# First-layer attention: scores made a second time with keys on partitions, the probabilities used without a transpose, and a new order of work

## The edit

The scores are made as before (queries on partitions), but only for the row maxima, which one reduction over all four banks takes. The maxima, laid out with the four heads of bank b in columns 32b to 32b+3 of a 128-column tile, are turned once by TensorE and copied by ScalarE. Then the masks go into the four banks again (turned masks), the scores are made a second time with keys on partitions, and a product of a constant of minus ones (`minus_head`) with the turned maxima subtracts each query's maximum. One exponential per bank then gives probabilities that stand the way the product with the values wants them. The row sums come from a product with ones (`ones_by_half`), already spread over the features, and ScalarE forms their reciprocal as exp(-ln(x)). The sums on VectorE, its reciprocal, the transposes of the probabilities and both copies out of PSUM are gone. All keys of `PLACES` are new, so every engine's order is; only those of TensorE are shown. Two constants are added to a packed input and a third mask to the masks.

```diff
--- before.py
+++ after.py
@@ -76,7 +76,7 @@
 PACKS = {
     "tok": [("w_tok", FC * E), ("cls", E), ("is_cls", TOK)],
     "l0": [("wqk0", KC * 2 * E), ("wv0", KC * E), ("wo0", KC * E), ("bqk0", 4), ("bv0", E), ("bo0", E),
-           ("headmask", 2),
+           ("headmask", 2), ("ones_by_half", 64), ("minus_head", 4 * TOK),
            ("wqk1", KC * 2 * E), ("wv1", KC * E), ("wo1", KC * E), ("bqk1", 4), ("bv1", E), ("bo1", E),
            ("rope_cos", E), ("rope_sin", 128)],
     "l0f": [("w_gate0", KC * NE0), ("b_gate0", NE0), ("w_exp0", KC * NE0 * E), ("b_exp0", E),
@@ -111,29 +111,30 @@
 
 PLACES = {
     "pe": {
-        "begin": (57, 76.4, 82.4, 100.2, 107.3),
-        "front": (-27.9, -16.9, -10.1, 7.1, 9.4, 9.6, 14, 24.9, 26.1, 26.1, 26.1, 29.3, 32.9, 42.1, 43.8, 49.8, 49.8,
-                  51.5, 60, 60, 60.7, 69.6, 70.4, 71, 73.6, 74.5),
-        "back": (-10.5, -10.2, -2.2, 1.1, 6.3, 12.1, 13.7, 18.1, 18.5, 19.1, 21.8, 22.9, 26.7, 27.5, 27.6, 32.1, 34,
-                 34, 34, 39.2, 48, 52.7, 58.3, 71.4, 73.3),
+        "begin": (43.2, 57.9, 57.9, 62.8, 82),
+        "front": (-1.1, 7.3, 10.6, 11.7, 15.5, 15.5, 17.2, 17.8, 18, 24.3, 24.3, 31.6, 32.1, 36.2, 36.3, 42.2, 42.2,
+                  43.8, 44.4, 49.5, 52.5, 52.5, 52.6, 52.8, 56, 56.9),
+        "back": (-27.6, -17.3, -9.8, -6.5, -4.1, 8.2, 10, 10.4, 14.9, 14.9, 16.1, 16.5, 25.2, 25.2, 26, 26, 26.2, 26.2,
+                 26.2, 34.3, 35, 37.5, 42.3, 46.4, 54.3),
     },
     "act": {
-        "begin": (85, 126.2),
-        "front": (-5.6, -5.4, 2.3, 11.2, 15.3, 17, 25.1, 27.1, 34.5, 39.5, 44.9, 46.1, 52.9, 52.9, 55, 62.8, 63.6, 64.6),
-        "back": (-12.2, 0.8, 10.3, 15, 15, 20.1, 20.1, 20.1, 20.1, 20.1, 22.8, 23.9, 23.9, 28.6, 31.2, 33.5, 33.9,
...
@@ -261,8 +262,8 @@
         ix = two("ix", [128, 8], U32)
         ixf = two("ixf", [128, 2])
         mxs, ssum, rsum = two("mxs", [128, 1]), two("ssum", [128, 1]), two("rsum", [128, 1])
-        mxh = two("mxh", [128, H0])
-        rden = two("rden", [128, H0])
+        mxh = two("score_max", [128, 128])
+        mT = two("score_maxT", [128, TOK])
         c0, c1, cw = two("c0", [128, 8]), two("c1", [128, 8]), two("cw", [128, 8])
         p12, rp = two("p12", [128, 1]), two("rp", [128, 1])
         rt, w2, t9, s1, vd, code = (two(n, [128, 4]) for n in ("rt", "w2", "t9", "s1", "vd", "code"))
@@ -302,7 +302,7 @@
         cleared = sem("rows_cleared")
         w_landed, shared_landed = sem("expert_weights_landed"), sem("shared_weights_landed")
         pool_ready = sem("pool_ready")
-        own_f = {e: sem(f"{e}_front_step") for e in ("dve", "pool")}
+        own_f = {e: sem(f"{e}_front_step") for e in ("dve", "act")}
         own_b = {e: sem(f"{e}_back_step") for e in ("dve", "act")}
 
         stats, rstd_ready, norm = (
@@ -466,36 +465,46 @@
                             pe.wait_ge(v_copied[k], nth(i, 0, 1, u))
                         mm(view(PS[u][:tk, b, :], 0, [TOK, 4], [1, tk]), identb[:, :tk],
                            view(masks[:], k * TOK, [0, 4], [1, tk]), start=True, stop=False)
+                    strips = [slice(32 * b, 32 * b + 32) for b in range(4)]
                     for c in range(KC):
                         for b in range(4):
-                            strip = slice(32 * b, 32 * b + 32)
                             last = mm(view(PS[u][:tk, b, :], 2 * c * TOK, [TOK, 2], [1, tk]),
-                                      qT[u][strip, c * TOK:c * TOK + tk],
-                                      view(kPT[u][strip], 2 * c * TOK, [TOK, 2], [1, tk]), start=False, stop=(c == KC - 1))
-                            if c == KC - 1:
-                                last.then_inc(scores, 1)
-                    for hf in (0, 1):
+                                      qT[u][strips[b], c * TOK:c * TOK + tk],
+                                      view(kPT[u][strips[b]], 2 * c * TOK, [TOK, 2], [1, tk]), start=False, stop=(c == KC - 1))
+                    last.then_inc(scores, 1)
+                    mask_turned = view(masks[:], 2 * k * TOK, [0, 4], [1, tk])
+                    yield
+                    pe.wait_ge(maxed, nth(i, k, 2, u))
+                    tp(PS[u][:, 3, 0:tk], mxh[u][:tk, :], C["turner"][:tk, :tk]).then_inc(max_turned, 1)
+                    for b in range(3):
+                        mm(view(PS[u][:tk, b, :], 0, [TOK, 4], [1, tk]), identb[:, :tk], mask_turned, start=True, stop=False)
+                    yield
+                    pe.wait_ge(max_copied, nth(i, k, 2, u))
+                    mm(view(PS[u][:tk, 3, :], 0, [TOK, 4], [1, tk]), identb[:, :tk], mask_turned, start=True, stop=False)
+                    for j in range(4):
+                        for b in range(4):
+                            mm(PS[u][:tk, b, j * TOK:j * TOK + tk], kPT[u][strips[b], j * TOK:j * TOK + tk],
+                               qT[u][strips[b], j // 2 * TOK:j // 2 * TOK + tk], start=False, stop=False)
+                    for j in range(4):
+                        for b in range(4):
+                            last = mm(PS[u][:tk, b, j * TOK:j * TOK + tk], C["minus_head"][strips[b], j * TOK:j * TOK + tk],
+                                      mT[u][strips[b], :tk], start=False, stop=(j == 3))
+                    last.then_inc(shifted, 1)
+                    for c in range(KC):
                         yield
-                        for hd in range(8 * hf, 8 * hf + 8):
-                            if hd % 4 == 0:
-                                pe.wait_ge(exped, nth(i, 4 * k + hd // 4, 8, u))
-                            last = tp(PS[u][:tk, hd // 4, (hd % 4) * TOK:(hd % 4) * TOK + tk],
-                                      dA[u][:tk, hd * TOK:hd * TOK + tk], C["turner"][:tk, :tk])
-                        last.then_inc(p_turned, 1)
-                    yield
-                    pe.wait_ge(pt_act, nth(i, k, 2, u))
-                    pe.wait_ge(rden_ready, nth(i, k, 2, u))
-                    for c in range(KC):
-                        last = tp(PS[u][:, 1, c * TOK:c * TOK + tk], rdx[u][:tk, c * 128:(c + 1) * 128], C["turner"][:tk, :tk])
-                    last.then_inc(rden_turned, 1)
-                    yield
-                    pe.wait_ge(pt_dve, nth(i, k, 2, u))
-                    for c in range(KC):
+                        pe.wait_ge(exped, nth(i, 4 * k + 2 * c + 1, 8, u))
+                        for half in (0, 1):
+                            for q in range(4):
+                                hd = 8 * c + 2 * q + half
+                                last = mm(PS[u][32 * q:32 * q + 32, 1, c * TOK:c * TOK + tk], C["ones_by_half"][:tk, half * 32:(half + 1) * 32],
+                                          dA[u][:tk, hd * TOK:hd * TOK + tk], start=(half == 0), stop=(half == 1))
+                        if c == KC - 1:
+                            last.then_inc(rden, 1)
                         for half in (0, 1):
                             for q in range(4):
                                 hd = 8 * c + 2 * q + half
                                 last = mm(PS[u][32 * q:32 * q + 32, 0, c * TOK:c * TOK + tk], vS[u][:tk, hd * 32:(hd + 1) * 32],
-                                          kPT[u][:tk, hd * TOK:hd * TOK + tk], start=(half == 0), stop=(half == 1))
+                                          dA[u][:tk, hd * TOK:hd * TOK + tk], start=(half == 0), stop=(half == 1))
                     last.then_inc(av, 1)
                     yield
                     pe.wait_ge(attended, nth(i, k, 2, u))
@@ -688,6 +697,7 @@
 
             def front(u, i):
                 tk = tokens(u, i)
+                own = Steps(act, own_f["act"])
                 for k in (0, 1):
                     if k == 1:
                         yield
@@ -695,21 +705,20 @@
                         yield
                         copy_turn(u, "f", nth(i, 1, TF, u), bank=0, to=2).then_inc(turn_copied["f"], 1)
                         yield from copy_q(u, tk, i, 1)
+                    yield
+                    act.wait_ge(max_turned, nth(i, k, 2, u))
+                    A(mT[u][:, :tk], PS[u][:, 3, 0:tk], ACT.Copy).then_inc(max_copied, 1)
                     for b in range(4):
-
                         yield
-                        act.wait_ge(maxed, nth(i, 4 * k + b, 8, u))
-                        for hd in range(4 * b, 4 * b + 4):
-                            last = A(dA[u][:tk, hd * TOK:hd * TOK + tk], PS[u][:tk, hd // 4, (hd % 4) * TOK:(hd % 4) * TOK + tk],
-                                     ACT.Exp, scale=float(D0) ** -0.5, bias=mxh[u][:tk, hd:hd + 1])
-                        last.then_inc(exped, 1)
-                    yield
-                    act.wait_ge(p_turned, nth(i, 2 * k, 4, u))
-                    turned_heads = [512, 2], [TOK, 4], [1, tk]
-                    A(view(kPT[u][:tk], 0, [4 * TOK, 2], [TOK, 4], [1, tk]), view(PS[u][:tk, 0, :], 0, *turned_heads), ACT.Copy).then_inc(pt_act, 1)
-                    yield
```

(77 more changed lines are left out.)

## The computation

```python
# k = 0
qkv = einsum('bsi,oi->bso', x, W_qkv) + b_qkv
logits = einsum('bhqd,bhkd->bhqk', q, k) * scale
attn = softmax(logits, axis=-1)
values = einsum('bhqk,bhkd->bhqd', attn, v)
out = einsum('bsd,od->bso', values, W_out) + b_out
# k = 1: the same on rotated queries and keys, with
scores = where(causal, scores, -inf)
```

## The kernel as it stood

| | |
|---|---|
| measured, three runs | 1047.91, 1050.39, 1051.59 us; median 1050.39 |
| the profiled execution | 1052.24 us, its span 1050.4 us |
| TensorE matmul (PE) busy | 843.8 us, 80% |
| weight load (PEld) busy | 585.2 us, 56% |
| VectorE (DVE) busy | 650.1 us, 62% |
| ScalarE (ACT) busy | 359.1 us, 34% |
| GpSimd (POOL) busy | 276.7 us, 26% |
| mean granted clock of TensorE | 0.887 |

### Its profile

The page is one execution under the profiler, slowest core; times in us unless marked ns, Lnnn a source line. Parts: engine busy times, 40 slices in busy tenths (PEclk is TensorE's granted clock), DMA queues, the critical chain, the costliest instruction groups (busy, mean ns, idle before and its releaser), DMA issues. The chain is left out here.

```text
span 1050.4 us, 16248 instructions
## 1 busy us (share of the span) xinstructions
PE 843.8 (80%) x5500; PEld 585.2 (56%) x5501; DVE 650.1 (62%) x1833; ACT 359.1 (34%) x999; POOL 276.7 (26%) x396
## 2 busy tenths in 40 slices
PE   5697878788877888877878878878675959999991
PEld 3455646646646656656557556556253526666661
DVE  1557776766878767777776877766544514444444
ACT  1313414314415314333233244143130425555550
POOL 3002512512514304306006015125042530000044
PEclk9679898998999898999988999987756979999996
DMA  9500000010000010000000000000260821111133
GB/s 392 168 15 1 2 6 1 2 35 1 2 6 1 2 35 1 1 6 1 20 17 1 6 1 1 6 1 1 97 269 26 283 65 46 45 45 45 47 99 115
DMA packets 25193, 50.14 MB, mean 48 GB/s; under 512 B 4662, under 2 KB 21148, under 8 KB 23580
## 3 DMA queue, kind: packets, MB, share of 16 engines
q1 hardware_dynamic: 19692, 38.80, 10.4%
q0 software_dynamic: 3840, 4.49, 1.6%
q10 hardware_dynamic: 1584, 5.83, 1.5%
HBM read 37.05 MB, written 12.03 MB: 47 GB/s over the span
## 5 line engine op out<-in xcount | busy, mean ns | idle before, releaser
L1329 PE MATMUL ps<-arena,xsT 128*128 (+1 forms) x264 | 127.6, 608 | 0.2 <-DVE xsT L1490 0.2
L404 PE MATMUL ps<-arena,xT 128*119 128x256 f32 (+4 forms) x360 | 87.5, 367 | 36.9 <-ACT xT L668 28.0
L823 POOL TENSOR_TENSOR rstd<-ve,roots 119x1 f32<-119x1 f32 (+1 forms) x60 | 37.4, 623 | 274.1 <-DVE ve L909 274.1
L668 ACT ACTIVATE xT<-ps 128x238 f32<-128x238 f32 x70 | 24.9, 369 | 202.5 <-PE ps L395 202.4
L872 POOL TENSOR_TENSOR pair_exponents<-decay_sums 128x7 f32<-128x7 f32 (+16 forms) x170 | 87.5, 553 | 24.0 <-DVE decay_sums L1127 24.0
L404 PEld LDWEIGHTS ps<-arena,xT 128*119 128x119 f32 (+1 forms) x360 | 53.6, 185 | 57.1 <-ACT xT L668 32.7
L517 PE MATMUL ps<-arena,xT 128*119 128x512 f32 (+1 forms) x160 | 82.2, 661 | 0.0
L990 DVE TENSOR_REDUCE mxh<-ps 119x4 f32<-119x476 f32 (+1 forms) x80 | 48.7, 609 | 34.6 <-PE ps L472 34.6
L1329 PEld LDWEIGHTS ps<-arena,xsT 128*128 128x128 f32 x264 | 48.9, 196 | 36.4 <-issue 34.8
L1460 POOL DMA_INDIRECT token_rows<-expert_out,posu x20 | 22.3, 1114 | 164.0 <-DMA expert_out<-y 158.2
L1344 PE MATMUL ps<-arena,hmT 128*128 (+1 forms) x264 | 64.5, 388 | 0.7 <-ACT hmT L1411 0.7
(11 more groups left out here) (310 smaller groups left out, 1822.2 us busy)
## 6 DMA issues: line engine op xcount, KB each, us to landing
arena<-in_experts SPq DMA_DIRECT2D x6, 1536.0 KB, 14.8
arena<-in_experts ACTq DMA_DIRECT2D x3, 1536.0 KB, 15.9
arena<-in_patches SPq DMA_DIRECT2D x10, 357.0 KB, 3.3
arena<-in_l SPq DMA_DIRECT2D x1, 3455.5 KB, 26.3
expert_rows<-zeros SPq DMA_DIRECT2D x24, 128.0 KB, 6.8
xs<-expert_rows SPq DMA_DIRECT2D x24, 128.0 KB, 2.1
expert_out<-y SPq DMA_DIRECT2D x24, 128.0 KB, 1.7
arena<-in_l SPq DMA_DIRECT2D x1, 2757.0 KB, 11.4
```

The source lines that it names most:

```text
L404: last = mm(PS[u][:tk, bank, lo:lo + n], xT[u][:, c * TOK:c * TOK + tk], w[:, c * n:(c + 1) * n], start=(c == 0), stop=(c == KC - 1))
L668: return A(xT[u][:, to * TOK:(to + 2) * TOK], PS[u][:, bank, 0:2 * TOK], ACT.Copy)
L823: G.tensor_tensor(rstd[u][:tk, :], ve[u][:tk, :], roots[:tk, 0:1], ALU.pow).then_inc(rstd_ready[half], 1)
L1329: last = mm(PS[u][:, 1 + p, :], xsT[u][:, c * 128:(c + 1) * 128], view(arena[:], e_at + (p * KC + c) * FF, [1, FF]), start=(c == 0), stop= ...
```

## Measured

The kernel now needs 5.8% more time.

The changed kernel takes 1110.8 us (median of four runs, 1108.97 to 1111.98) against 1050.68 us: ratio 1.0575, 95% interval 1.055 to 1.0601. It is 60 us slower, where 20 us faster was forecast.

A forecast was written before the change was run, and what follows sets the result against it. No engine was taken as full, TensorE as closest. With VectorE relieved, a group was to take 68 instead of 70 us; 2 us in each of ten groups gives 20 us, about 1030 us, range 992 to 1068.

The forecast's parts named there:

- TensorE is closest to the limit: Where the change acts, no engine is full: TensorE is busy 57.80 us of a 70 us stretch, VectorE 52.14, ScalarE 25.10.
- a way to the other side: TensorE already the limit, only 3 of its added 6.7 us won back: group 73 to 74 us, about 1085; slower 0.34.
- A group takes about 70 us: Attention stretch: 16 maxima reductions in 140 us, four to a pass, so four passes and two groups, about 70 us each.
- VectorE loses at least 7 us per group: Row sums, a copy, small steps and most maxima reductions leave VectorE: at least 3.5 us per pass, 7 per group.
- TensorE gains 6.7 us of work per group: Masks, second scores, subtraction and row sums add 5.6 us per pass, transposes remove 2.25: 3.35 per pass, 6.7 per group.
- The relief of VectorE shortens TensorE's waits: TensorE's 12 us idle per group, waits for VectorE and ScalarE products, was to fall to 3.5 in a 68 us group.
- Durations carry over from the rows: Throughout the sum, work was priced at times from the profile rows of the kernel before; no separate size was given.

## Review

### Why the prediction was wrong

The main cause is the new order of work: it makes TensorE wait longer, and the products behind the waits run at half clock. Of the change's two parts, the new computation alone, under the order of before, took 1051.1 us (ratio 1.0009, 0.9987 to 1.003); with the new order it took 1110.8 us. TensorE's instructions are the same 7160 in both. Over the whole kernel the new order made them 32.2 us longer in busy time (880.3 against 848.1) and TensorE idle for 29.2 us more (229.9 against 200.7). Over four whole groups in the middle, it was 21.1 us more busy time, at a mean clock of 0.88 instead of 0.96, and 7.4 us more idle time. So the clock is the larger part of the price there, and the waits themselves are the rest; a slower product can also lengthen a wait elsewhere, so the two do not separate cleanly.

The new order runs the chain of one group (output product, addition, statistics, inverse root, normalization, transpose) with no TensorE work of the other group in between. TensorE waits 3.0 to 3.3 us at three transposes per group, and the granted clock is then 0.50 for the next products: the expert products, the first products of the back, and those of queries and keys. That the half clock behind the waits costs time was shown by useless products: issued inside these waits, they brought the changed kernel from 1110.8 to 1059.6 us, while the same products outside the waits brought it to 1178.7 us.

The Trainium skill, page "TensorE: Matmul & The Clock Gate", section "HAM oscillation — how this bites in real kernels", describes a loop whose waits for data let the clock fall each time, so that each round starts at half rate; the trace agrees, with 0.50 in the 4 us behind each wait. The same page, section "What's actually happening", puts the penalty of the ramp at a kernel's start below 1% of a typical span; here the clock fell anew behind three waits in each group, and filling them gave back 4.6% (51.2 of 1110.8 us).

The prediction point by point:

- *TensorE is closest to the limit (57.80 of 70 us), VectorE next.* Right. It also named a way to the other side, 3 to 4 us more per group and 1085 us in all, but for another reason, the added work.
- *A group takes about 70 us, since 140 us hold the maxima of four passes.* Misread: the four passes do not fill the stretch. The passes' first reductions start at 389.4, 427.1, 463.5, 499.8 and then 539.6 us, so two groups take 150.2 us and one 75.1. In the changed kernel a group takes 81.9 us. The forecast rests on the difference per group and hardly on this length.
- *VectorE loses at least 7 us per group.* Right: 80 us less in ten groups.
- *TensorE gains 6.7 us of work per group.* Mis-sized: the new products took 4.6 us per pass instead of 5.6 (the second masks 1.1, the second scores 1.1, the subtraction 1.0, the sums 1.2, and 0.3 for turning the maxima, which the prediction left out), and what went was 2.6 us per pass instead of 2.25, since two small transposes went with the large ones. So 2.0 us net per pass and 4 per group. The added work was overpriced, and it is not what made the kernel slower.
- *The relief of VectorE shortens TensorE's waits from 12 us per group to 3.5.* This is the step that failed. The sum also had no term at all for the new order. TensorE's idle time was 206.6 us before, 229.9 us after, and still 200.7 us with the new computation under the old order; per group, over four groups, it was 13.1, 14.4 and 12.6 us. A shorter sum of work on VectorE does not shorten a wait that is the latency of a chain of small steps (addition, statistics, inverse root on GpSimd, normalization), nor one that VectorE's fixed order sets. In the changed kernel the longest waits are of this kind: 63.9 us ahead of the transposes of `xa` and 38.9 us ahead of those of `xn`, where the kernel before had 7.9 and 12.0 us.
- *Durations carry over from the rows.* The sum priced unchanged work at its old durations. Three unchanged groups of products became 41 us longer, others shorter (the pair products by 12 us, the first masks by 6). The waits had moved: ahead of the first masks TensorE waited 30.1 us in the kernel before and 0.8 in the changed one. The same products as a whole took 32.2 us longer in the new order than in the old.

Where the half clock falls matters too. Two of the three waits are followed by work that the rest waits for; here is one instance of each:

| products behind the wait | changed kernel, us | with useless products in the waits, us |
|---|---|---|
| gate and twelve expert products | 0.97 + 7.23 | 0.58 + 5.39 |
| start of the back | 2.86 + 1.90 + 0.98 + 1.61 | 1.51 + 1.05 + 0.58 + 1.12 |

That is 5.3 us per group, some 50 us in ten groups, and filling just these two waits gave back 46.6 us. Behind the third wait, the products of queries and keys run at half clock as well, but what follows them, TensorE's pair products, waits for exponents from VectorE. Filling it too gave another 4.6 us, hardly above the noise, and moving 2.0 us of real TensorE work into it gave nothing (1110.5 us). That move left half clock behind the wait at the place read, so it says little about the clock.

Open: why the new computation under the order of before gains nothing, with 93 us less work on VectorE. Over four groups TensorE's busy time is then about as before (248.99 against 247.90 us) although work was added, at a clock of 0.96 instead of 0.93, and its idle time shrinks by 2.3 us in all (50.2 against 52.5). The order was fitted by hand, and another might use the relief. Useless products were not tried in the kernel before or with the new computation under the old order, so whether they would take either below 1050 us is not known. That the old computation takes 1153.7 us under the new order shows that the order costs with either computation, not how much of it is the change's alone, since its extra steps were placed by hand.

### What to carry to other kernels

When work is moved off an engine, ask which waits that work was setting: a wait that is the latency of a chain of small operations stays as long as it was. In an interleaved kernel, put TensorE work of the other half between a product and the transpose that needs its normalized result; count waits of about 3 us as more than their length, because the products behind them may run at half clock. Read the clock by short stretches, and look at whether what follows is waited for, before pricing a slower clock. When a change brings a new computation and a new order, measure each alone.

### What the runs showed of the hardware that had not been expected

Products whose results are never used shortened the kernel by 51.2 us when issued inside waits of about 3 us. A wait split in two, 1.03 us ahead of a product of 1.12 us and 2.0 us of work, and then 1.97 us, was still followed by half clock at that place. Halving the width of products with 32 rows at four places of the array cost almost nothing: in the changed kernel, at a granted clock of 1.00, the 32 instructions of the second scores, 119 columns each, took 1.11 us, against 1.08 us for the 16 of twice the width that make the first scores. The order alone changed how long the same 2573 products took: 270.12 us of busy time in one order, 248.99 us in the other.
